# A two-layer gated cross-attention kernel: the second layer written out in one planned order, its probabilities and values split into fp32r highs and rests

## What was changed

- A class `Order1` and a function `second_layer` lay out all four batches of the second layer as one list of steps, and every engine walks that list, without loops. Each product takes the one of two PSUM banks that the plan expects to be free first. The next group's K, Q, S and M are dealt over the tiles of the group before also where a batch ends, and so are V of the next batch and the layer norm, the experts (H, WT, Z) and the output of the last one.
- The values are stored as a high (V1H, copied by ScalarE) and a rest (V1L, subtracted by VectorE). ScalarE writes the exponential to PT1 (fp32, one buffer), GpSimd copies it to PH1 (fp32r), VectorE writes PL1 = PT1 - PH1.
- PT times V becomes three fp32r products for each half: V1H x PH1, V1L x PH1, V1H x PL1.
- Wq1 and Wo1 hold one group instead of four and two, and are loaded again for each group.

```diff
+class Order1(Order):
+    BANKS = 2
+    PE = {"TX": .6, "V": 1.25, "K": .71, "Q": .83, "S": .21, "M": .25, "R": 1.0, "Y": .9, "H": 1.1, "WT": .5,
+          "Z": .9, "ST": .72, "PH": 0., "PVh": .95, "PVl": .5}
...
+def second_layer(B, G1, NT, NS, QT):
...
+    def window(G):
+        extra = beside(G)
+        for t in range(NT):
...
+            if t == NT - 1 and G + 1 < NG:
+                flush(lambda: ("K", G + 1, 4) in o.stack_at)
+                while o.closed < G + 2:
+                    o.piece(late=True)
+            if t == 0 and G >= 1:
+                o.other(("copyout", G - 1))
+            slot(0)
+            o.other(("PL", m))
+            if m + 1 < NG * NT:
+                o.other(("ST", m + 1, 0))
+            slot(1)
+            if m + 1 < NG * NT:
+                o.other(("ST", m + 1, 1))
+                o.other(("exp", m + 1))
+                o.other(("PH", m + 1))
+            slot(2)
...
+            o.other(("PVh", m))
+            slot(3)
+            o.other(("PVl", m))
+            slot(4)
...
-        Wq1 = sb("Wq1", [P, KC, G1 * J * D1], F32, mB)
-        Wo1 = sb("Wo1", [D1, 2, J, D], F32, mB)
+        Wq1 = sb("Wq1", [P, KC, J * D1], F32, mB)
+        Wo1 = sb("Wo1", [D1, J, D], F32, mB)
...
-        V1 = sb("V1", [P, len(KT1), G1, D1 + 1], F32, mB)
+        V1H = sb("V1H", [P, len(KT1), G1, D1 + 1], F32R, mB)
+        V1L = sb("V1L", [P, len(KT1), G1, D1], F32R, mB)
+        PT1 = sb("PT1", [P, HQ], F32, mB)
+        PH1 = sb("PH1", [P, 2, HQ], F32R, mB)
+        PL1 = sb("PL1", [P, 2, HQ], F32R, mB)
...
+                if kind == "PH":
+                    m = step[1]
+                    w = KT1[m % T1][1]
+                    pool.wait_ge(exp1_done, m + 1)
...
+                    if m >= 2:
+                        pool.wait_ge(pv1_done, m - 1)
+                    nc.gpsimd.tensor_copy(PH1[0:w, m % 2, :], PT1[0:w, :]).then_inc(p1_hi, 1)
...
-                    mm = te.matmul(PS[0:D1 + 1, 6 + h, :], V1[0:w, t, g, :], PT[0:w, n % 2, h * BANK:(h + 1) * BANK],
-                                   start=(t == 0), stop=(t == T1 - 1))
...
+                elif kind == "PVh":
...
+                    te.wait_ge(p1_hi, m + 1)
...
+                    for h in range(2):
+                        p = PH1[0:w, m % 2, h * BANK:(h + 1) * BANK]
+                        te.matmul(PS[0:D1 + 1, 6 + h, :], V1H[0:w, t, g, :], p, start=(t == 0), stop=False)
+                        te.matmul(PS[0:D1, 6 + h, :], V1L[0:w, t, g, :], p, start=False, stop=False)
+                elif kind == "PVl":
...
+                    te.wait_ge(p1_lo, m + 1)
+                    for h in range(2):
+                        mm = te.matmul(PS[0:D1 + 1, 6 + h, :], V1H[0:w, t, g, :], PL1[0:w, m % 2, h * BANK:(h + 1) * BANK],
+                                       start=False, stop=(t == T1 - 1))
+                    mm.then_inc(pv1_done, 1)
...
+                elif kind == "exp":
+                    m = step[1]
+                    w = KT1[m % T1][1]
+                    ae.wait_ge(st1_ready, m + 1)
+                    if m >= 1:
+                        ae.wait_ge(p1_lo, m)
+                    ae.activation(PT1[0:w, :], PS[0:w, 2 + 2 * (m % 2):4 + 2 * (m % 2), :].rearrange("p a n -> p (a n)"),
                                   ACT.Exp, scale=D1 ** -0.5).then_inc(exp1_done, 1)
...
+                elif kind == "PL":
+                    m = step[1]
+                    w = KT1[m % T1][1]
+                    ve.wait_ge(p1_hi, m + 1)
+                    if m >= 2:
+                        ve.wait_ge(pv1_done, m - 1)
+                    ve.tensor_tensor(PL1[0:w, m % 2, :], PT1[0:w, :], PH1[0:w, m % 2, :].bitcast(F32), ALU.subtract
+                                     ).then_inc(p1_lo, 1)
```

More of the change, by code:

```diff
@@ L57, in count @@
             return min(4, self.NT - 4 * step[2])
-        return {"Q": 2, "K": 4, "Y": 4, "AX": 2, "F": 5, "EA": 2, "EB": 2}.get(step[0], 1)
+        return self.PARTS.get(step[0], 1)
     def other(self, step):
@@ L71, in part @@
         if i == 0:
-            h = min(range(3), key=lambda h: (h == self.held, self.free[h]))
+            h = min(range(self.BANKS), key=lambda h: (h == self.held, self.free[h]))
             self.bank[step], self.turn[step] = h, self.uses[h]
@@ L105, in piece @@
                 return False
-            if min(self.free[h] for h in range(3) if h != self.held) > self.pe + .05:
+            if min(self.free[h] for h in range(self.BANKS) if h != self.held) > self.pe + .05:
                 return False
@@ L270, in first_layer, with count, part, bank_free @@
     return o
+class Order1(Order):
+    BANKS = 2
+    PE = {"TX": .6, "V": 1.25, "K": .71, "Q": .83, "S": .21, "M": .25, "R": 1.0, "Y": .9, "H": 1.1, "WT": .5,
+          "Z": .9, "ST": .72, "PH": 0., "PVh": .95, "PVl": .5}
+    DVE = {"S": .66, "M": .75, "V": .6, "K": .6, "Q": .7, "R": .4, "Y": .8, "H": 2.6, "Z": .8, "PL": 1.25, "var": 2.0,
+           "xn": 1.5, "rowmax": .3}
+    ACT = {"TX": .7, "WT": .5}
+    PARTS = {"V": 2, "K": 4, "Q": 4}
+    def count(self, step):
+        return self.PARTS.get(step[0], 1)
+    def part(self, step, i):
+        super().part(step, i)
+        if step[0] in ("V", "K", "Q") and i == self.count(step) - 1:
+            self.dve += .5
+            self.free[self.bank[step]] += .5
+            self.stack_at[step] = self.free[self.bank[step]]
+    def bank_free(self):
+        return min(self.free[h] for h in range(self.BANKS) if h != self.held) <= self.pe + .05
+    def piece(self, late=False):
+        G, i = divmod(self.next_piece, self.NS + 1)
+        c = min(i // (self.NS // 4), 3)
+        if G >= self.B * self.G0 or ("K", G, c + 1) not in self.stack_at:
+            return False
+        if not late:
+            if self.pe < self.stack_at["K", G, c + 1]:
+                return False
+            if not self.bank_free():
+                return False
+        if i < self.NS:
+            self.part(("S", G, i), 0)
+            if i == self.NS - 1:
+                self.other(("rowmax", G))
+        else:
+            if not late and self.dve + .1 > self.pe:
+                return False
+            self.part(("M", G), 0)
+            self.other(("mrow", G))
+            self.closed = G + 1
+        self.next_piece += 1
+        return True
@@ new lines, in second_layer, with start_up, beside, put @@
+def second_layer(B, G1, NT, NS, QT):
+    o = Order1(B, G1, NT, NS)
+    NG = B * G1
+    ROWS = NS // 4
+    def start_up():
+        for step in (("var", 0, 0), ("root", 0, 0), ("xn", 0, 0)):
+            o.other(step)
+        for t in range(QT, QT + 3):
+            o.item(("V", 0, t))
+        o.item(("TX", 0, 0, 0))
+        o.item(("TX", 0, 0, 1))
+        for i in range(2):
+            o.item(("Q", 0, i))
+        o.other(("wq", 1))
+        for c in range(5):
+            o.item(("K", 0, c))
+            o.piece()
+            o.piece()
+        for t in [*range(QT), *range(QT + 3, QT + 6)]:
+            for i in range(2):
+                o.part(("V", 0, t), i)
+                o.piece()
+                o.piece()
+        while o.closed == 0:
+            o.piece(late=True)
+    def beside(G):
+        b, g = divmod(G, G1)
+        at = {}
+        def put(n, *steps):
+            at.setdefault(n, []).extend(steps)
+        if G >= 1:
+            put(3, ("R", G - 1))
+            for i in range(ROWS):
+                put(4 + i, ("Y", G - 1, i))
+            put(4 + ROWS, ("wo", G))
+        if G + 1 < NG:
+            put(0, ("Q", G + 1, 0))
+            put(1, ("Q", G + 1, 1))
+            if G + 2 < NG:
+                put(3, ("wq", G + 2))
+            for c, n in enumerate((1, 2, 4, 5, 6)):
+                put(n, ("K", G + 1, c))
+        if g == 0:
+            first = QT + 6 if b == 0 else 8
+            for n, t in enumerate(range(first, NT)):
+                put(n, ("V", b, t))
+            if b >= 1:
+                put(13, ("var", b - 1, 1), ("root", b - 1, 1))
+                put(14, ("xn", b - 1, 1))
+        if g == 1 and b >= 1:
+            put(0, ("TX", b - 1, 1, 0))
+            put(1, ("TX", b - 1, 1, 1))
+            put(4, ("H", b - 1, 0))
+            put(6, ("H", b - 1, 1))
+            put(8, ("WT", b - 1))
+            put(10, ("Z", b - 1, 0))
+            put(11, ("Z", b - 1, 1))
+            put(12, ("out", b - 1))
+        if g == G1 - 2 and b + 1 < B:
+            put(10, ("ctx", b + 1), ("var", b + 1, 0), ("root", b + 1, 0))
+            put(11, ("xn", b + 1, 0))
+            put(12, ("TX", b + 1, 0, 0))
+            put(13, ("TX", b + 1, 0, 1))
+        if g == G1 - 1 and b + 1 < B:
+            for t, n in enumerate((4, 6, 8, 10, 11, 12, 13, 14)):
+                put(n, ("V", b + 1, t))
+        return at
+    queue = []
+    def next_part():
+        step, i = queue[0]
+        if i == 0 and not o.bank_free():
+            return False
+        queue.pop(0)
+        o.part(step, i)
+        while queue and queue[0][0][0] not in RING:
```

(222 more changed lines are left out.)

504 lines of the change are left out of this document (233 added, 271 removed).

## The program it belongs to

```python
# second layer's attention: 16 heads in 4 key/value groups, head size 96
hidden = concatenate([context, latents], axis=1)        # 1601 + 256 keys
q = (latents @ Wq.T).reshape(b, q_len, 16, 96)
k = (hidden @ Wk.T).reshape(b, s_len, 4, 96)
v = (hidden @ Wv.T).reshape(b, s_len, 4, 96)
scores = einsum('bkgqd,bksd->bkgqs', q, k) / sqrt(96)
attn = softmax(scores)
out = einsum('bkgqs,bksd->bkgqd', attn, v) @ Wo.T
x = x + tanh(g_xattn[1]) * out
# then: layer norm, route each row to one of 8 rank-16 experts, add
```

## Where the time went without the edit

| what | value |
|---|---|
| time, median of 3 (lowest to highest) | 2752.99 us (2751.9 to 2753.14) |
| profiled execution: its own time / span | 2748.63 / 2746.6 us |
| busy share of the span: PE / DVE / ACT / POOL | 96% / 46% / 32% / 2% |
| mean granted TensorE clock | 0.973 |
| second layer's share, from about 1163 us to the end | 1584 us, 240 key tiles |
| exponential of one tile, 128x1024 (L1165) | mean 1024 ns, x240 |
| PT times V (L991) | 469.1 us busy, x960, mean 594 ns |
| rough scores (L951) and their max (L1353) | x512, means 550 and 642 ns |

### Profiler output for the unedited kernel

How to read it: one execution, slowest core, us unless ns; L and a number is a source line. 1 busy time by engine, 2 the same in 40 slices (tenths; PEclk the granted TensorE clock), 3 DMA queues, 4 the chain that set the end, 5 groups by cost and what they waited for, 6 DMA issues and landing times.

```text
span 2746.6 us, 34450 instructions
## 1 busy us (share of the span) xinstructions
PE 2639.1 (96%) x12312; PEld 1359.2 (49%) x12312; DVE 1276.6 (46%) x3311; ACT 870.9 (32%) x1036; POOL 53.8 (2%) x121
## 2 busy tenths in 40 slices
PE   7899999999999999799999999999999999999998
PEld 4344433443344333356555556555555655555564
DVE  5656776677666774134333243432243341442332
ACT  1444444444444445312222212222122222122221
POOL 3000000000000000000000000000000000000000
PEclk8899999999999999899999999999999999999998
DMA  4130300030003000020010000010100010100000
GB/s 156 39 97 9 93 9 1 4 96 10 1 4 94 13 1 1 17 84 1 12 53 8 11 22 1 12 60 1 32 1 12 1 60 1 31 1 12 12 0 8
DMA packets 36580, 74.10 MB, mean 27 GB/s; under 512 B 13107, under 2 KB 18227, under 8 KB 36407
## 3 DMA queue, kind: packets, MB, share of 16 engines
q1 hardware_dynamic: 29382, 36.29, 5.3%
q0 software_dynamic: 7024, 35.54, 4.2%
HBM read 53.31 MB, written 2.10 MB: 20 GB/s over the span
## 4 chain that ended last, share of the span: by engine, by line
PE 71%; DVE 2%; issue 1%; ACT 1%; DMA 0%; DVEq 0%; ACTq 0%
PE PS L991 15%; PE PS L938 7%; PE PS L919 6%; PE PS L965 5%; PE PS L951 4%; PE PS L978 4%; PE PS L979 4%; PE PS L980 4%; PE PS L944 4%; PE PS L892 4%; PE PS L876 3%; PE PS L877 3%; PE PS L810 3%; PE PS L960 1%; PE PS L835 1%
## 5 line engine op out<-in xcount | busy, mean ns | idle before, releaser
L1255 DVE CUSTOM_DVE_ANT_0 junk<-PS,mq 128x400 bf16<-128x400 f32 (+1 forms) x1024 | 557.7, 573 | 226.7 <-PE PS L810 217.9
L1112 ACT ACTIVATE PT<-PS 128x1024 f32<-128x1024 f32 (+1 forms) x416 | 425.1, 1024 | 507.8 <-PE PS L877 507.5
L991 PE MATMUL PS<-PT,V 128*97 128x512 f32 (+1 forms) x960 | 469.1, 594 | 0.0
L1165 ACT ACTIVATE PT<-PS 128x1024 f32<-128x1024 f32 (+1 forms) x240 | 245.7, 1024 | 662.7 <-PE PS L980 661.3
L1353 DVE TENSOR_REDUCE pm<-PS 128x1 f32<-128x466 f32 x512 | 325.2, 642 | 167.1 <-PE PS L951 166.1
L810 PE MATMUL PS<-KX,QX 96*128 96x400 bf16 (+1 forms) x1024 | 329.9, 342 | 12.3 <-DVE RC L1279 6.4
L876 PE MATMUL PS<-QX,KX 98*128 98x512 bf16 (+1 forms) x832 | 323.0, 388 | 7.2 <-DMA QX<-NMT 7.2
L877 PE MATMUL PS<-mT,identb 128*128 128x512 bf16 (+1 forms) x832 | 321.5, 386 | 0.0
L892 PE MATMUL PS<-PT,VX 128*32 128x256 f32 (+1 forms) x3328 | 270.5, 397 | 15.7 <-ACT OS L1119 8.1
L951 PE MATMUL PS<-K1H,Q1H 96*128 96x466 f32 x512 | 275.8, 550 | 10.1 <-DVE Q1L L1349 10.1
L978 PE MATMUL PS<-Q1H,K1H 98*128 98x512 f32 (+1 forms) x480 | 255.5, 532 | 0.0
(11 more groups left out here) (143 smaller groups left out, 2172.6 us busy)
## 6 DMA issues: line engine op xcount, KB each, us to landing
C<-in_ctxT POOLq DMA_DIRECT2D x7, 3202.0 KB, 12.0
Wo<-in_wo POOLq DMA_DIRECT2D x16, 768.0 KB, 6.2
KX<-KS SPq DMA_DIRECT2D x192, 50.0 KB, 2.2
QX<-QS SPq DMA_DIRECT2D x192, 32.0 KB, 2.0
Wq<-in_wq SPq DMA_DIRECT2D x1, 3072.0 KB, 21.2
C<-in_ctxT SPq DMA_DIRECT2D x3, 800.0 KB, 12.1
out_x<-X SPq DMA_DIRECT2D x8, 256.0 KB, 2.7
X<-in_x SPq DMA_DIRECT2D x1, 1536.0 KB, 7.1
```

The costliest lines, as they stand in the source:

```text
L991: mm = te.matmul(PS[0:D1 + 1, 6 + h, :], V1[0:w, t, g, :], PT[0:w, n % 2, h * BANK:(h + 1) * BANK], start=(t == 0), stop=(t == T1 - 1))
L1112: ae.activation(PT[0:w, m % 2, :], PS[0:w, 2 + 2 * (m % 2):4 + 2 * (m % 2), :].rearrange("p a n -> p (a n)"), ACT.Exp, scale=D0 ** -0.5).t ...
L1255: ve.tensor_tensor_reduce(junk[:, bank_of[step], 0:w], PS[:, bank(step), 0:w], mq[:, row % QT, s:s + w], 1.0, MASKED, ALU.add, ALU.max, pm ...
```

## On the chip

New time over old: 1.0148, so slower.

The changed kernel takes 2789.74 us (median of 4, 2782.12 to 2800.46) against 2752.44 us for the kernel before in the same comparison: ratio 1.0148, 95% interval 1.0100 to 1.0196. It is slower by some 37 us, where 100 us less was forecast.

The account below looks back on a forecast made before the run. TensorE was taken to set the pace in the second layer: 2753 - 72 (split) - 13 (batch waits) - 15 (scores VectorE paces) = 2653 us. The prediction was 2652 us, range 2605 to 2705.

Parts of the forecast that it names:

- The split of the probabilities: Second layer, probabilities times values: six fp32r products take 1.38 us instead of 1.68, saving 0.30 us a tile, 72 us.
- One order across batches: Second layer, TensorE at batch starts and ends: other work fills waits, about 13 us, plus an estimated 15 us for scores.
- 13 us of waits at the batches' ends: TensorE's waits for rests of queries and normalised rows, 10.1 + 6.6 us: three of four places get other work.
- an estimated 15 us more: Scores at batch starts and ends that VectorE paces and the records show as busy: 15 us saved.
- The exponential, the copy on GpSimd and the subtraction on VectorE fit into a tile: Second layer, each tile: 1.0, at most 1.9 and at most 1.5 us in series, at most 4.4 against 6.2 us.
- The kernel ends slower if GpSimd and VectorE hold each other up, or if the copy takes over 3 us: Second layer tiles: a period 0.5 us above today's 6.6 gives 2873 us; chance of slower 0.06.

## Review

### Why the prediction was wrong

The forecast was 2652 us (2605 to 2705); the kernel took 2789.7 us against 2752.4 us before. The main cause of its being slower is the place of one step in the planned order. The negative maxima of a group are turned on TensorE directly ahead of the scores that need them, and split, transfer and landing take 3.5 us. TensorE waits for them 16 times, 47.9 us, and with twelve of these waits goes a stretch of 7 to 14 us at a granted clock of 0.50; in the second layer that makes 206 us at half clock against 66 us before. Two edits show it. With the maxima closed one tile earlier, and nothing else changed, the kernel took 2722.6 us, 63 us less on the same footing and 0.7% below the kernel before. With 13 products of no use put into each wait it took 2743.6 us, 42 us less, with the clock at 1.00 where it had been 0.50. The changed kernel's own time is known to some 13 us on that footing, so both gains are clear of the noise. This one step turns a kernel 22 us faster than the one before into one 41 us slower. It is not the whole of the miss, which is some 140 us: with the step moved and the old arithmetic, the new order still cost 59 us where 28 us of gain had been forecast, and that part is open in detail.

Step by step:

- The split of the probabilities saves 0.30 us a tile, 72 us: right. The six fp32r products took 1.40 us. Undoing the split alone cost 70 us with the late maxima and 81 us with the early ones.
- One order across batches saves 13 us of waits at the batches' ends and an estimated 15 us more, and nothing stands against it: wrong, and this is the step that failed. Some 12 us of waits did go (10.1 us for the rests of the queries, and 1.7 of 6.6 us for normalised rows), but that this is near 13 is luck in part: only some 5.7 of the 10.1 us lay at the starts of batches, the others within them went too, and 4.4 of the 6.6 us lay at the end of the last batch, where nothing could fill them. Of the 15 us there is no sign: the time that weight loads of rough scores wait for a max reduction grew from 31.6 to 46.1 us. Above all the term took the new order for the old one with gaps closed. The kernel before turns the next group's maxima about a tile ahead: to the next group's first scores its trace has 6.8 us or more in all groups but each batch's first, and 4.2 us or more there, filled with other products. The new order has 3.5 to 3.6 us in 15 of 16 places, and nothing in them in all but three. With the kernel before's arithmetic the new order costs 110 us as it stands and 59 us with the maxima a tile earlier, where a gain of 28 us was forecast.
- The exponential, the copy on GpSimd and the subtraction on VectorE fit into a tile: right. They take 1.02, 1.04 and 1.22 us. TensorE's waits for the copy and the subtraction are 6.9 and 4.6 us in all, and the kernel without them, with plain fp32 products in their place, is 70 us slower, about what these products cost more.
- The kernel ends slower if GpSimd and VectorE hold each other up, or if the copy takes over 3 us, with a chance of 0.06: it ended slower, but by another way, which was not among those weighed; the copy took 1.04 us. That the plan's code closes the maxima only in the last tile (`t == NT - 1`), right ahead of `ST` of the next group, stood in the diff.

The sum with the runs' own differences: 2745 us, plus 110 us for the order, less 70 us for the split, is 2785 us, the 1.5% measured. By the profiled executions the order's part is 45 us of idle TensorE and 59 us of longer busy time, up to 51 of them by the slow clock. What the order costs even with early maxima, 59 us, is about half slow clock (28 us) and 16 us of idle TensorE, a sum of small waits; no run takes these away one by one, and the rest stays open. VectorE's pace in the max reductions is not the main part of it: with reductions of 64 instead of 466 columns the new order gained 19 us and the kernel before 14 us, though these reductions, at 220 ns, still paced the rows of rough scores in part.

### What to carry to other kernels

When a change replaces an order of work, look for each step with a long tail behind it (here a turn, a split and a transfer, 3.5 us) and count what other work the new order has between it and its first reader; an arithmetic gain of 0.3 us a tile is 4.5 us in a group of 15 tiles, and one such gap a group took 63 / 16 = 3.9 us of it away again. On TensorE count a gap of about 3 us as up to twice its length: the wait itself, and the products behind it at half speed. A plan that closes a prerequisite "at the latest ahead of its reader" made the latest point the usual one here, in 15 of 16 groups.

### What the runs showed of the hardware that had not been expected

A wait of 3.2 us on TensorE was followed by a granted clock of 0.50 for 8 us and more although TensorE was busy the whole time, and 13 products of no use put into the wait (3.2 us of work) kept it at 1.00: over 16 such waits the kernel became 42 us faster by products of which nothing is used. Three waits of 1.95 us in the same kernel were followed by no such stretch. The same stretch from 1416 to 1424 us held 20 matmuls in one kernel and 37 in the other.

GpSimd's copy of 128x1024 from fp32 to fp32r took 1044 ns, about as long as ScalarE's exponential of the same tile (1024 ns), and VectorE's subtraction of two such tiles 1216 ns. The Trainium skill, "GPSIMD Engine Reference", section "4.1 Engine selection", calls one-input work on GpSimd roughly line-rate; this copy agrees, at 1.0 ns a column.
